# First stacks loaded by unit, later stacks in paced pieces, the second hidden layer's first split moved, the last chunk in pairs

### Which function is being tuned?

```python
q, k, v = (split_heads(x @ W.T + b) for W, b in ...)      # 16 heads of 16
q, k = rope(q), rope(k)
att = softmax(where(mask, q @ k.T / 4, -inf))              # 4096 x 4096, causal, per head
x = layernorm(x + (att @ v).merged @ Wo.T + bo)
h = silu(tlin(x, w1_w, w1_s)) * tlin(x, w2_w, w2_s)        # 1024 wide
h = gelu(tlin(h, h1_w, h1_s))                              # 1024 -> 1024
h = gelu(tlin(h, h2_w, h2_s))                              # 1024 -> 1024
x = layernorm(x + tlin(h, w3_w, w3_s))                     # 1024 -> 256
```

### Which lines change?

In `project`, ScalarE's twelve loads of a first stack chunk are issued over the four units of a chunk (4, 4, 2, 2) where all twelve stood behind the fourth. In `attend`, TensorE waits for the second value buffer's zeroed padding at quad 1, not ahead of quad 0. The stack loads of quads 1 to 3 are 48 pieces (one head's q or k of one pair of parts, 128 KB each) where they were 30; a wait on TensorE's finished groups stands before every second piece, three or four groups apart, and the loads of quad 1 begin behind group 6. The parts of the second layer's input lie where the high parts of h1's weights were (a tile is 4 x 128 strided columns), and VectorE makes those of the first chunk inside `widen`, each as the product that read its place has finished. In `narrow`, the last chunk's norm and store go by two pairs of row tiles.

```diff
@@ -204,10 +204,11 @@
                     act.wait_ge(t1_ready, UNITS * n)
                     act.wait_ge(t2_ready, UNITS * n)
                     load(n - 1 + BUFS)
-                if m == 3 and 2 <= n < 2 + FIRST_EARLY:
-                    for slot in range(SLOTS):
-                        act.wait_ge(parts_stored[slot], 16 * PARTS * (n - 1))
-                    front.load_first(act, qp_d, kp_d, n - 2)
+                if 2 <= n < 2 + FIRST_EARLY:
+                    if m == 0:
+                        for slot in range(SLOTS):
+                            act.wait_ge(parts_stored[slot], 16 * PARTS * (n - 1))
+                    front.load_first(act, qp_d, kp_d, n - 2, range(m, len(TERMS), UNITS))
 
         @block.gpsimd
         def _(pool):
@@ -413,11 +414,13 @@
             def load(u, quad):
                 q_v = qp_d.rearrange("a (q h d) n t -> a q d h n t", q=NQUAD, d=HD)
                 k_v = kp_d.rearrange("a (q h d) n t -> a q d h (n t)", q=NQUAD, d=HD)
+                start = 6 if quad == 1 else last_group[(quad - 1) * NCH - 1] + 1
                 for r, (qa, ka) in enumerate(TERMS):
                     part = slice(r * HD, (r + 1) * HD)
                     for h in range(QUAD):
+                        pool.wait_ge(probs_used, start + 7 * (QUAD * r + h) // 2)
                         pool.dma_start(qst[u][part, :, h, :], q_v[qa, quad, :, h]).then_inc(stacks_loaded[quad], 16)
-                    pool.dma_start(kst[u][part, :, :], k_v[ka, quad]).then_inc(stacks_loaded[quad], 16)
+                        pool.dma_start(kst[u][part, h, :], k_v[ka, quad, :, h]).then_inc(stacks_loaded[quad], 16)
 
             def load_values(u, quad):
                 pool.dma_start(vq[u][:, 0:NT * QUAD * VW], v_d[quad].rearrange("p n i e -> p (n i e)")
@@ -427,11 +430,7 @@
                 pool.wait_ge(*projected[f"v_stored{i}"])
             load_values(0, 0)
             nc.gpsimd.memset(vq[1][:, NT * QUAD * VW:], 0.0).then_inc(pad_ready, 1)
-            pool.wait_ge(first_loaded[NCH - 1], 12 * 16)
-            load(1, 1)
-            load_values(1, 1)
-            for quad in range(2, NQUAD):
-                pool.wait_ge(probs_used, last_group[(quad - 1) * NCH - 1] + 1)
+            for quad in range(1, NQUAD):
                 load(quad % 2, quad)
                 load_values(quad % 2, quad)
             pool.wait_ge(probs_used, last_group[PREP_QUAD * NCH - 1] + 1)
@@ -526,6 +525,8 @@
                     pe.wait_ge(out_taken, n)
                 if j == 0 and n % NCH == 0:
                     pe.wait_ge(values_loaded[quad], 16)
+                    if quad == 1:
+                        pe.wait_ge(pad_ready, 1)
                 pe.wait_ge(probs_ready, QUAD * (g + 1))
                 for h in range(QUAD):
                     at = j * QUAD * VW + h * VW
@@ -537,7 +538,6 @@
             for name in ("lin_ready", "t2_ready", "v_taken"):
                 pe.wait_ge(*projected[name])
             pe.wait_ge(front.pad_ready, 1)
-            pe.wait_ge(pad_ready, 1)
             done = 0
             for g, (n, j) in enumerate(groups):
                 for h in range(QUAD):
@@ -548,7 +548,7 @@
                             if quad == 0:
                                 pe.wait_ge(first_loaded[c], 12 * 16)
                             elif m % NCH == 0:
-                                pe.wait_ge(stacks_loaded[quad], 30 * 16)
+                                pe.wait_ge(stacks_loaded[quad], 2 * QUAD * len(TERMS) * 16)
                         row_unit(r)
                     done = before[QUAD * g + h]
                     if j == 0 and h == 0:
@@ -712,16 +712,29 @@
         self.pad_ready = sem("pad_ready")
         self.ones_loaded = sem("ones_loaded")
         self.first_loaded = [sem(f"first_loaded{c}") for c in range(NCH)]
+        self.h2_high = sem("h2_high")
+        self.h2_ready = sem("h2_ready")
         self.h2w_loaded = sem("h2w_loaded")
         self.h2w_split = sem("h2w_split")
         self.h2_loaded = sem("h2_loaded")
 
 
-    def load_first(self, queue, qp_d, kp_d, c):
+    def h2_part(self, b, c):
+        return self.h2[:, 4 * b:4 * b + 4, c * P:(c + 1) * P]
+
+    def split_h2(self, nc, dve, m, c, source):
+
+        src = source[c // 4][:, c % 4, :].rearrange("p (a t) -> p a t", t=P)
+        nc.vector.tensor_copy(self.h2_part(0, c), src).then_inc(self.h2_high, 1)
+        dve.wait_ge(self.h2_high, m * FK + (c + 1))
+        nc.vector.tensor_tensor(self.h2_part(1, c), src, self.h2_part(0, c).bitcast(F32), ALU.subtract).then_inc(self.h2_ready, 1)
+
+    def load_first(self, queue, qp_d, kp_d, c, terms=range(len(TERMS))):
 
         q_v = qp_d.rearrange("a (q h d) n t -> a q d n h t", q=NQUAD, d=HD)
         k_v = kp_d.rearrange("a (q h d) n t -> a q d n h t", q=NQUAD, d=HD)
-        for r, (qa, ka) in enumerate(TERMS):
+        for r in terms:
+            qa, ka = TERMS[r]
             part = slice(r * HD, (r + 1) * HD)
             queue.dma_start(self.qst[part, c, :, :], q_v[qa, 0, :, c]).then_inc(self.first_loaded[c], 16)
             queue.dma_start(self.kst[part, :, c * CH:(c + 1) * CH], k_v[ka, 0, :, c]).then_inc(self.first_loaded[c], 16)
@@ -901,6 +914,7 @@
         h1w_at = -(-nc.sbuf_base // 32) * 32
         sb("h1w", [P, 2, FK, F])
         h1w = [nc.alloc_sbuf_tensor_at(f"wi_h1w_{a}", [P, FK, F], F32R, offset=h1w_at + 4 * k * FK * F) for k, a in enumerate("hl")]
+        front.h2 = nc.alloc_sbuf_tensor_at("fr_h2", [P, FK, F], F32R, offset=h1w_at)
         h1w_raw = nc.alloc_sbuf_tensor_at("wi_h1w_raw", [P, FK, F], F32, offset=h1w_at + 4 * FK * F)
         silu = sb("silu", [P, 2, CH])
         gated = sb("gated", [P, 2, CH])
@@ -1052,6 +1066,10 @@
                     for c in range(FK):
                         split_weight(dve, front.h2w_high[:, c, :], front.h2w_low[:, c, :], front.h2w_raw[:, c, :],
                                      front.h2w_split, 2 * c)
+                    dve.wait_ge(front.h2_loaded, 32)
+                    for c in range(FK):
+                        dve.wait_ge(hid_ready, n * FK + c + 1)
+                        front.split_h2(nc, dve, 0, c, front.h2f)
 
 
 
@@ -1068,14 +1086,13 @@
             return keep.enter_context(nc.semaphore("na_" + name))
 
         h2w = [front.h2w_high, front.h2w_low]
-        w3_at = -(-nc.sbuf_base // 32) * 32
-        sb("w3", [P, 2, FK, D])
+        w3_at = -(-nc.sbuf_base // 32) * 32 + 4 * FK * F
+        sb("h2_w3", [P, FK * F + 2 * FK * D])
         w3 = [nc.alloc_sbuf_tensor_at(f"na_w3_{a}", [P, FK, D], F32R, offset=w3_at + 4 * k * FK * D) for k, a in enumerate("hl")]
         w3_raw = nc.alloc_sbuf_tensor_at("na_w3_raw", [P, FK, D], F32, offset=w3_at + 4 * FK * D)
         hs = sb("hs", [P, FK])
         s3 = sb("s3", [P, D])
         h2f = [front.h2f, [sb(f"h2f_{b}", [P, FK // 2, CH]) for b in range(2)]]
-        h2 = [sb(f"h2_{a}", [P, FK, CH], F32R) for a in "hl"]
         h3f = sb("h3f", [P, 2, CH])
         h3 = [sb(f"h3_{a}", [P, FK, CH], F32R) for a in "hl"]
         x1 = sb("x1", [P, TPC, D])
@@ -1094,8 +1111,7 @@
         power_ready = sem("power_ready")
         h2_loaded = [sem(f"h2_loaded{u}") for u in range(2)]
         x1_loaded = sem("x1_loaded")
-        h2_high = sem("h2_high")
-        h2_ready = sem("h2_ready")
+        h2_ready = front.h2_ready
         hid_ready = sem("hid_ready")
         hid_taken = sem("hid_taken")
         h3_high = sem("h3_high")
@@ -1125,9 +1141,13 @@
         def _(pool):
             nc.gpsimd.memset(power[:, :], -0.5).then_inc(power_ready, 1)
             pool.wait_ge(power_ready, 1)
-            with pool.Fori(0, NCH) as n:
+            with pool.Fori(0, NCH - 1) as n:
                 pool.wait_ge(var_ready, n + 1)
                 nc.gpsimd.tensor_tensor(rstd[:, :], var[:, :], power[:, :], ALU.pow).then_inc(rstd_ready, 1)
+            for p in range(2):
+                pair = slice(2 * p, 2 * p + 2)
+                pool.wait_ge(var_ready, NCH + p)
+                nc.gpsimd.tensor_tensor(rstd[:, pair], var[:, pair], power[:, pair], ALU.pow).then_inc(rstd_ready, 1)
 
         @block.sync
         def _(sp):
@@ -1151,10 +1171,17 @@
                 if n + 1 < NCH:
                     sp.wait_ge(y_scaled, n + 1)
                     sp.dma_start(x1[:, :, :], x1_d[n + 1]).then_inc(x1_loaded, 16)
-                sp.wait_ge(out_ready, n * TPC + TPC)
-                sp.dma_start(out.rearrange("(n i p) d -> n p i d", i=TPC, p=P)[NCH - 1 - n], y[:, :, :]).then_inc(out_stored, 16)
-
-            sp.wait_ge(out_stored, 16 * (NCH + 1))
+                rows = out.rearrange("(n i p) d -> n p i d", i=TPC, p=P)[NCH - 1 - n]
+                if n + 1 < NCH:
+                    sp.wait_ge(out_ready, n * TPC + TPC)
+                    sp.dma_start(rows, y[:, :, :]).then_inc(out_stored, 16)
+                else:
+                    for p in range(2):
+                        pair = slice(2 * p, 2 * p + 2)
+                        sp.wait_ge(out_ready, n * TPC + 2 * p + 2)
```

(41 more changed lines are left out.)

### What did one profiled run look like?

The page is one execution under the profiler, slowest core; times in us unless marked ns, Lnnn a source line. Parts: engine busy times, 40 slices in busy tenths (PEclk is TensorE's granted clock), DMA queues, the critical chain, the costliest instruction groups (busy, mean ns, idle before and its releaser), DMA issues.

```text
span 2837.9 us, 39313 instructions
## 1 busy us (share of the span) xinstructions
PE 2739.1 (97%) x14880; PEld 1429.8 (50%) x14880; DVE 1902.2 (67%) x4001; ACT 1350.5 (48%) x2641; POOL 112.4 (4%) x151
## 2 busy tenths in 40 slices
PE   8889899999999999999999999999999998999998
PEld 4423233333333333333333332588888887888886
DVE  7889799888888887888887775633333352443343
ACT  3426566777776776777777776411211111001100
POOL 3302000010000020000000000000000000000000
PEclk9979899999999999999999999999999999999999
DMA  7734400017000053000001000311111132111100
GB/s 207 192 79 61 63 3 3 3 23 86 3 4 5 6 63 56 5 3 3 1 3 39 19 3 10 105 67 57 57 60 58 42 126 102 45 63 70 44 15 23
DMA packets 94732, 133.46 MB, mean 47 GB/s; under 512 B 30582, under 2 KB 68214, under 8 KB 90838
## 3 DMA queue, kind: packets, MB, share of 16 engines
q1 hardware_dynamic: 81436, 96.25, 10.6%
q0 software_dynamic: 5472, 23.34, 6.7%
q10 hardware_dynamic: 7648, 11.54, 1.4%
HBM read 83.77 MB, written 47.32 MB: 46 GB/s over the span
## 4 chain that ended last, share of the span: by engine, by line
PE 68%; issue 21%; DVE 6%; DMA 2%; ACT 1%; ACTq 1%; SPq 0%; POOL 0%; another core or an unknown queue 0%; POOLq 0%; DVEq 0%
PE at_o L532 18%; PE at_row L499 16%; PE at_key L513 15%; PE wi_f L970 15%; DVE at_segmax L584 3%; DVE fr_masked L580 1%; ACT at_probs L648 1%; DMA maxima<-at_maxrows 1%; PE at_key L516 1%; PE wi_p L820 1%; PE pr_main L130 1%; DVE pr_parts L251 1%; PE pr_rot L141 1%; PE pr_v L151 0%; DVE pr_full L247 0%
## 5 line engine op out<-in xcount | busy, mean ns | idle before, releaser
L648 ACT ACTIVATE at_probs<-at_key 128x512 f32<-128x512 f32 (+3 forms) x2304 | 1128.0, 567 | 523.6 <-PE at_key L513 367.9
L584 DVE TENSOR_REDUCE at_segmax<-at_row 128x1 f32<-128x512 f32 x1792 | 1143.1, 684 | 183.4 <-PE at_row L499 179.3
L513 PE MATMUL at_key<-fr_q_stack,fr_k_stack 99*128 99x512 bf16 (+3 forms) x1152 | 416.3, 366 | 14.9 <-DMA fr_q_stack<-maxima 10.6
L499 PE MATMUL at_row<-fr_k_stack,fr_q_stack 96*128 96x512 bf16 (+3 forms) x1152 | 406.0, 377 | 19.1 <-POOL at_values L429 13.3
L513 PE MATMUL at_key<-at_q_stack,at_k_stack 99*128 99x512 bf16 (+3 forms) x1152 | 403.9, 366 | 6.9 <-ACT at_probs L648 6.3
L499 PE MATMUL at_row<-at_k_stack,at_q_stack 96*128 96x512 bf16 (+3 forms) x1152 | 408.7, 365 | 1.7 <-DVE at_segmax L584 1.1
L532 PE MATMUL at_o<-at_probs,at_values 128*32 128x512 f32 (+3 forms) x2304 | 288.7, 574 | 0.0
L532 PE MATMUL at_o<-at_probs,fr_values 128*32 128x512 f32 (+3 forms) x2304 | 287.9, 572 | 0.0
L580 DVE CUSTOM_DVE_ANT_0 fr_masked<-at_row,fr_causal 128x384 f32<-128x384 f32 (+3 forms) x512 | 243.7, 483 | 54.7 <-PE at_row L499 54.3
L499 PEld LDWEIGHTS at_row<-fr_k_stack,fr_q_stack 96*128 96x128 bf16 x1152 | 110.6, 99 | 316.9 <-DVE at_segmax L584 159.7
L499 PEld LDWEIGHTS at_row<-at_k_stack,at_q_stack 96*128 96x128 bf16 x1152 | 110.8, 98 | 307.7 <-DVE at_segmax L584 163.5
(11 more groups left out here) (116 smaller groups left out, 2733.5 us busy)
## 6 DMA issues: line engine op xcount, KB each, us to landing
hidden<-wi_h SPq DMA_DIRECT2D x64, 256.0 KB, 2.0
na_h2f<-hidden SPq DMA_DIRECT2D x8, 1024.0 KB, 7.7
q_parts<-pr_parts SPq DMA_DIRECT2D x48, 128.0 KB, 2.4
k_parts<-pr_parts SPq DMA_DIRECT2D x48, 128.0 KB, 3.3
at_q_stack<-q_parts POOLq DMA_DIRECT2D x48, 128.0 KB, 23.7
at_k_stack<-k_parts POOLq DMA_DIRECT2D x12, 512.0 KB, 28.1
values<-pr_vals SPq DMA_DIRECT2D x32, 136.0 KB, 4.1
outputs<-at_outs SPq DMA_DIRECT2D x128, 34.0 KB
```

Source lines behind the costliest of these rows:

```text
L499: last = nc.tensor.matmul(bank[:, 0:w], qst[u][0:SROWS, c, h, i * P:(i + 1) * P], kst[u][0:SROWS, h, s * CH:s * CH + w], start=True, stop= ...
L513: last = nc.tensor.matmul(bank[:, q0:CH], kst[u][0:SROWS + PARTS, h, j * P:(j + 1) * P], qst[u][0:SROWS + PARTS, c, h, q0:CH], start=True, ...
L584: nc.vector.tensor_reduce(segmax[:, n % 2, h * TPC + i, s:s + 1], row_ps[r % RING_R][:, 0:w], op=ALU.max, axis=AX.X).then_inc(rows_taken, 1)
L648: nc.scalar.activation(probs[:, g % RING_P, h, q0:CH], key_ps[m % RING_K][:, q0:CH], ACT.Exp).then_inc(probs_ready, 1)
```

### How long did it take before?

| what | value |
|---|---|
| median of three executions | 2837.89 us |
| the profiled execution: its time, its span | 2839.76 us, 2837.9 us |
| TensorE busy | 2739.1 us (97%) |
| VectorE, ScalarE, GpSimd busy | 1902.2, 1350.5, 112.4 us |
| VectorE busy in 150 to 170, 170 to 190 us | 19.83, 19.76 us of 20 |
| TensorE busy in 300 to 310, 310 to 320, 320 to 330 us | 7.27, 2.16, 10.00 us of 10 |
| its granted clock there | 1.00, 0.50, 0.65 |
| share of the DMA engines in 260 to 310 us | 1.00 to 1.05 |
| TensorE busy and granted clock in 2360 to 2390 us | 21.00 us of 30, 0.83 |
| last subtraction of a part on VectorE (L251), at 130.56 and at 135.03 us | 1.76 us (GpSimd busy for 1.21 us of it), 0.68 us (GpSimd idle) |
| first stack loads from the ScalarE queue: count, size, issue to landing | 36, 64 KB, 4.0 to 4.2 us |

### What was predicted before the run?

The prediction took TensorE to bound the kernel, 2739.1 us busy of 2837.9. Its terms, 7 + 7.9 + 12 + 9.5 + 3 = 39.4 us saved, gave 2798.5 us, range 2786 to 2814.

### What happened to the run time?

The edit saved 1.6% of the run time.

The kernel after takes 2792.64 us (median of four, 2791.13 to 2795.36) where the kernel before, run beside it, took 2837.9: a ratio of 0.9843 with a 95% interval of 0.9831 to 0.9854, 45 us less. The profiled execution took 2795.36 us, its span is 2793.6 us.

A forecast was written before the change was run, and what follows sets the result against it.

The forecast's parts named there:

- The spread first loads: Projection: two to four load issues per unit fit beside ScalarE's work, saving 7 us of TensorE's wait for the linear step.
- 7 us of the 13: Projection: 7 us counted of TensorE's 13.0 us wait for ScalarE's linear step, as VectorE is nearly full late there.
- The padding: Start of attention: only VectorE's cast remains to wait for; first row unit starts at 141.0, not 148.9: 7.9 us.
- The burst at quad 1: Stack loads: paced pieces let the small maxima transfer through; 10.6 us wait plus about 1.4 of slow clock, 12 us.
- The second layer: Ahead of the second layer: 9.0 us wait for its split, 2 still held, clock dip returns some 2.5; saves 9.5 us.
- waited 9.0 us for its split: Second layer's start: TensorE's 9.0 us wait put down to the split; ScalarE's last gelu and load issue still hold 2.
- The tail: Last chunk, VectorE's first step to store's issue, 6.7 us: two tiles a step and half the store save 3 us.
- half the store: Tail: half the store, together with two tiles a step instead of four, takes 3 us off.
- The rival: Attention: 144 paced pieces each hold VectorE 0.4 us or more, 58 us return, time 2856 us; chance of slower 0.02.

### Why the time fell, and where the prediction held

The main cause is that TensorE, busy for 97% of the span and executing in order, was held up less in four places, and that nothing later took the time back: its waits for the maxima (10.6 us) and for stored values and padding (13.3 us, of which 5.5 stay as one for VectorE), for the second layer's first operand (9.0 us to 1.4) and for ScalarE's linear step (13.0 us to 8.7) went or shrank. The time fell from 2837.9 to 2792.64 us (ratio 0.9843, 0.9831 to 0.9854). The largest part is the pace of the stack loads: with the same 48 pieces per quad issued in one burst the kernel took 2806.13 us, 13.5 more, mostly as a 12 KB transfer of maxima that TensorE needed then took 19.9 us to land and not 1.3. The forecast was 2798.5 us with 2786 to 2814 as its range. The total was met more closely than its terms.

**The spread first loads, forecast 7 us.** With the twelve load issues together again the kernel took 7.8 us more, and the projection ended 7.2 us later. The forecast took this as "7 us of the 13" of waiting. In the two traces TensorE's waits fell by only 4.3 us (13.0 to 8.7), but that pair is not typical: over all eight traces they are 6.1 to 8.7 us with the loads spread and 12.0 to 13.0 with them together, 5.5 us apart in the means, and the projection's end moves by 6.7. So waiting is most of it, as forecast; the granted clock (0.84 to 0.96 in 60 to 100 us in the three traces with the loads together, 0.91 to 1.00 in the five others) and VectorE's steps coming sooner can account for the rest, which was not separated.

**The padding, forecast 7.9 us.** The memset stood on GpSimd's queue behind the last stores of the values, and what was left was VectorE's cast. The two traces show 7.8 us between cast and first row unit. With TensorE's wait for that memset put back alone the kernel took 9.3 us more. Mechanism and size held.

**The burst at quad 1, forecast 12 us.** With the burst put back alone, the stretch from the fifth to the sixth block's maxima took 69.4 us beside 58.2, 11.2 us more; in the kernel before it took 73.2, 15.0 more. That is no effect of the larger pieces: another run with the old attention took 69.7. The 12 KB of maxima took 19.9 us to land in the burst and 1.3 with the pace. The mechanism is shown, and the 12 us lie within the 11.2 to 15.0. Beyond the wait itself (9.3 to 10.6 us) the stretch lost 1.8 and 1.9 us in two traces and 4.4 in that of before, where the forecast put 1.4.

**Missed: a later burst.** The forecast has no term for the burst that loaded quad 3's stacks while quad 2 was worked on. Before, the maxima there waited too: their load was issued 21.3 us behind their store (1077.22, 1098.47). TensorE lost a 3.1 us wait for ScalarE and some clock behind it, and the two blocks took 4.65 us longer than after. ScalarE itself had stood still for 2.9 us until a store of the outputs had landed. A second trace with the 30 larger pieces in a burst shows the same chain and lost 4.3 us; one with 48 small pieces in a burst has no such wait and lost nothing. So the size of the pieces seems to count here, on three traces; it was not tested by itself with the rest of the change in place.

**The second layer, forecast 9.5 us; the step that failed is its reason.** The forecast said that TensorE "waited 9.0 us for its split", and took the split's early place as what removes it. The traces give 10.4 us, but the place is worth only 2.4 of them: with the split put back behind all of the first layer's products the kernel took 2794.82 us, 2.2 more. TensorE then waits no longer ahead of the layer (1.4 us); its first eight groups of matmuls go at VectorE's pace, 8.11 us in place of 5.67. What cost most of the time was the semaphore that VectorE waited on. It was a copy, raised by SyncE only once the first layer's last stores had landed, so VectorE started at 2371.0 us though ScalarE's last gelu had ended at 2364.0. With the kernel before and only this wait moved to the loads' own semaphore VectorE started at 2364.15, so the chunk was there, and the time fell by 7.2 us (ratio 0.9979, 0.9969 to 0.9988). The trace of before said so: the idle time of VectorE ahead of its first cast is put down to SyncE's line there, and the forecast read only TensorE's releaser, the last link.

**The tail, forecast 3 us.** It gave 1.2 in the traces: 2.4 us less from the last tiles' first step to the last store's issue, and 1.2 us more from that issue to the end (7.7 us against 6.5), though the last store is half the size. The 6.7 us that the forecast set out from begin with the last two tiles, not with the last chunk, whose first two tiles came 5.6 us sooner (2819.08, 2824.65). The step that failed is "half the store": the half did land sooner, 2.1 us behind its issue where the whole took 2.9, but from the landing to the end it took 5.6 us where it had taken 3.6. All six traces with two stores have 7.6 to 7.7 us from the last issue to the end, the two with one store 6.5 and 6.6. The tail was not changed by itself, and what lengthens the end is open.

**The rival, 58 us for VectorE held up by the pieces.** It did not happen. VectorE's maximum over 128x512 took 683 ns in the mean both before and after in 190 to 430 us, where the pieces are issued after. A slower stretch just behind the first pieces (91.7 us where it was 87.4) looked like their price. But it took 91.7 us also in a run of the old attention, without paced pieces, and 88.0 in two runs with them: it goes with TensorE's granted clock, 0.90 over its first half where it took 91.7, 0.96 in the kernel before and 1.00 where it took 88.0.

The parts measured alone, the spread loads, the padding, the pace, the split's place and its semaphore, add up to 7.8 + 9.3 + 13.5 + 2.2 + 7.2 = 40.0 us, with the tail's 1.2 to 41.2 of the 45.3. The 4.65 us at quad 3's burst would close the sum, but each median is good to some 2 us only, and by the ratios to before four of the five come out 0.1 to 1.3 us larger.

### What carries over to other kernels?

A bulk prefetch that nothing waits for can still stall the core when a small transfer on the critical path falls into it: issue it in pieces tied to the consumer's progress, and look at how long the small transfer takes to land, not at the mean load of the DMA engines. When a wait names the engine that came last, follow it one link further back, to what that engine waited for: here 6.6 of the 9.0 us were a semaphore that another queue passed on late, and a 3.1 us wait for ScalarE was one for a store to land. One trace of each kernel is thin ground for a few us: the same attention code took 87.4 us for one stretch in one trace and 91.7 in another. Waiting on the transfer's own semaphore, and placing a wait just ahead of the first use, were each a change of one or two lines worth 7 to 9 us.

### What did the hardware show that was not expected?

- A 12 KB store issued from SyncE's queue took 19.9 us to land while 48 pieces of 128 KB and one of 1088 KB from GpSimd's queue were under way, and 1.3 us when they were paced. The pieces themselves took 20.1 to 20.8 us against 3.5 to 3.8.
- One stretch of attention took 87.4 to 88.9 us in five traces and 91.7 in three. Its first half, with the same work, took 38.4 us at a granted clock of 1.00 and 42.2 at 0.90.
- With the last store in two halves it took 7.6 to 7.7 us from the last issue to the end of the span in six traces, with one store 6.5 and 6.6 us in two, though the half landed 0.8 us sooner.
